# Routing and slot search of a mixture of experts put into one stage

## The chip, the cores and the metric

The kernel runs on one core of a Trainium2 chip. The metric is the device time of one launch in microseconds (us). The core has five engines with a queue of instructions each: TensorE (PE), VectorE (DVE), ScalarE (ACT), GpSimd (POOL) and SyncE (SP, which here issues DMAs only). They run side by side and wait for each other by semaphores.

## The reference

A small network of four layers, each with a residual and a layer norm: linear attention, a spectral layer, causal attention, and last a transformer layer with 8 experts. The change touches the routing of those experts. With T = 8192 tokens of 256 features, two experts per token and a capacity of 2560 slots per expert:

```
probs = softmax(x @ router_weight)            # 8192 x 8
top_p, top_i = top_k(probs, 2); top_p /= sum(top_p)
order = argsort(flat(top_i))                  # by expert, then by token
within = position in the expert's own list
keep = within < cap                           # cap = 2560
slot = expert * cap + within  -> token id, token row, weight
expert e: gelu(rows_e @ w1[e]) @ w2[e] * weight, added to the token's row
```

Tokens beyond the capacity are dropped, and slots that no token fills do nothing.

## The kernel before

One function per stage; each stage is a block of five instruction streams, and the next begins when all five streams have ended. The stages touched, in order:

`position_attention` (the last attention) goes over 8 turns of 8x128 tokens. At the end of each turn's tail ScalarE copies the logits of the turn (128 partitions x 8 x 8) out of PSUM (L1509) and SP stores them to DRAM (L1346). The last turn's copy closes the stage.

`route` loads the logits back in eight DMAs (L1733) and four constants behind them (L1734 to L1737). VectorE meanwhile fills `ones` and a tile of zeros (L1792, L1793). Then VectorE works on tiles of 128 partitions x 64 token tiles x 8 experts (512 columns): twice maximum, equality, first index (L1797 to L1804), then `chosen` (L1806). TensorE multiplies `chosen` with a triangle (places within a tile of 128 tokens) and with ones (tile counts), L1756 and L1757. VectorE scans the counts over the 64 tiles in six doubling steps (L1814 to L1818), forms base, place and value, and splits the value in two parts that bf16 can hold (L1819 to L1829). TensorE turns the parts so that a token tile lies on a partition (L1761) and turns base and end of each tile (L1768); ScalarE copies the turned parts to bf16 (L1779). `rank` and `bounds` go to DRAM (L1744, L1746). The token weights go to `xw`.

`slot_rows` loads both back, two experts side by side on 64 partitions each, and four constants (L1890 to L1896). It goes over 4 pairs of experts and 5 blocks of 512 slots. For each block POOL marks the slots beyond each tile's end (`beyond`, L1931), VectorE makes from it the mask of the tile that holds each slot (`within`, L1947), and TensorE picks by that mask the tile's table of 128 places for each of 128 slots (L1914, K = 64, two parts, 129 columns; the last column is the tile's first token). VectorE then compares the table with the place sought, with a sum as result (L1958), two chunks of 128 slots per PSUM bank, and copies the last column (L1963). There are 160 chunks in 80 uses of a bank, four banks in turn. After each pair four small instructions make the row numbers (L1977 to L1982); after the last, the rows go to DRAM (L1898).

`experts` loads three constants, the rows and the weights of expert 0 (L2062 to L2069). POOL gathers four times 128 rows per unit (L2099 to L2105), TensorE turns them (L2145), VectorE scales and splits them in a high and a low part (L2217, L2228, L2230) and also splits the weights of each expert. TensorE multiplies up (L2158) and down (L2172), 40 units in all. In TensorE's queue the turning of unit 1 stands ahead of the products of unit 0, so both units must be gathered before the first product. The order is written out in the loops, there is no planner.

## Time and profile before

| | us |
|---|---|
| median of 3 runs | 3351.65 (3351.07 to 3353.39) |
| profiled execution | 3349.64 |
| its span, first to last instruction | 3347.8 |
| VectorE busy, TensorE busy | 2471.8, 2826.6 |
| mean granted TensorE clock | 0.903 |

The page slices the span in 40 parts of 83.7 us and writes how busy each engine was in tenths. A timeline gives start and length of each instruction, or of a run of equal ones, and in brackets how long the engine was idle before it and what ended that. A granted clock of 0.50 is the lower of TensorE's two levels (1.2 GHz), 1.00 the upper (2.4 GHz).

### The profile page before, as it was taken

The numbers are of one execution on the slowest core, as the hardware profiler recorded it, in microseconds if no ns is written. First come the engines' busy times: TensorE is split into PE (matmuls) and PEld (weight loads), VectorE is DVE, ScalarE is ACT, GpSimd is POOL, SyncE is SP. The second block draws the span as 40 slices with busy tenths as digits, with TensorE's granted clock in tenths as the row PEclk, the third lists the DMA queues.
The fourth block names the chain that finished last, engine by engine and source line by source line (L and its number), as shares of the span: only waits on it lengthen the run. The fifth ranks groups of instructions, "written<-read, shape, count | busy, mean of one in ns | idle before, by whom it ended". The sixth has DMA issues, their size and how long they took to land. (4 is left out here: it accounts for less than half of the span.)

```text
span 3347.8 us, 47605 instructions
## 1 busy us (share of the span) xinstructions
PE 2826.6 (84%) x16804; PEld 1845.9 (55%) x16836; DVE 2471.8 (74%) x5355; ACT 1355.8 (40%) x2077; POOL 1443.6 (43%) x1584
## 2 busy tenths in 40 slices
PE   5888888769999999999956787534999999999992
PEld 2544544424444444444423555422889999999982
DVE  4888888768888888888717988757675666666663
ACT  2444444326666666666634444200221212222123
POOL 0223333312433432443338888613455555555434
PEclk8999999869999999999977777655999999999996
DMA  2222223274544454544211222221343343333226
GB/s 86 101 101 101 101 101 113 85 152 86 97 87 89 86 101 78 99 99 69 53 61 62 75 79 88 65 66 55 57 70 58 58 72 70 60 61 69 47 33 213
DMA packets 205407, 276.62 MB, mean 83 GB/s; under 512 B 39441, under 2 KB 162834, under 8 KB 201746
## 3 DMA queue, kind: packets, MB, share of 16 engines
q1 hardware_dynamic: 174450, 230.96, 26.7%
q0 software_dynamic: 30720, 42.62, 8.5%
q8 instruction: 134, 2.20, 0.3%
q14 instruction: 103, 0.84, 0.1%
HBM read 164.11 MB, written 109.40 MB: 82 GB/s over the span
## 5 line engine op out<-in xcount | busy, mean ns | idle before, releaser
L990 ACT ACTIVATE b_pt<-b_s 128x1024 f32<-128x1024 f32 (+3 forms) x768 | 603.7, 811 | 345.7 <-PE b_s L938 270.9
L1016 DVE TENSOR_REDUCE b_cmax<-b_ring 128x1 f32<-128x512 f32 (+2 forms) x704 | 464.6, 686 | 73.4 <-PE b_ring L895 54.1
L2200 ACT ACTIVATE e_hid<-e_h 128x512 f32<-128x512 f32 x320 | 192.0, 600 | 755.4 <-PE e_h L2158 722.4
L895 PE MATMUL b_ring<-b_aug_k,b_aug_q 108*128 108x512 bf16 (+3 forms) x1536 | 453.4, 336 | 44.1 <-DMA b_aug_k<-d_split 24.6
L2117 POOL DMA_INDIRECT d_rows_all<-e_out,e_row x160 | 264.8, 1655 | 287.1 <-DVE e_out L2262 250.5
L938 PE MATMUL b_s<-b_aug_q,b_aug_k 111*128 111x512 bf16 (+3 forms) x1280 | 382.1, 317 | 1.1 <-ACT b_pt L990 0.9
L2172 PE MATMUL e_o<-e_w_high,e_hid_high 128*128 128x256 f32 x1280 | 362.0, 283 | 0.0
L2172 PE MATMUL e_o<-e_w_low,e_hid_high 128*128 128x256 f32 x1280 | 361.6, 283 | 0.0
L2172 PE MATMUL e_o<-e_w_high,e_hid_low 128*128 128x256 f32 x1280 | 358.9, 280 | 0.0
L1124 POOL TENSOR_SCALAR_AFFINE_SELECT b_pt<-b_pt 128x512 f32<-128x512 f32 x256 | 162.6, 635 | 436.0 <-ACT b_pt L990 436.0
L1013 DVE CUSTOM_DVE_ANT_0 b_ring<-b_ring,b_mask_f 128x384 f32<-128x384 f32 (+1 forms) x512 | 314.7, 636 | 31.3 <-PE b_ring L895 25.4
L957 PE MATMUL b_av<-b_pt,b_v 128*32 128x512 f32 (+3 forms) x3072 | 327.3, 498 | 2.6 <-POOL b_pt L1124 2.6
L2262 DVE TENSOR_SCALAR e_out<-e_o,e_weight 128x256 f32<-128x256 f32 x160 | 70.0, 479 | 291.2 <-PE e_o L2172 291.1
L2158 PE MATMUL e_h<-e_xt_high,e_w_high 128*128 128x512 f32 x640 | 257.6, 402 | 0.0
L2158 PE MATMUL e_h<-e_xt_low,e_w_high 128*128 128x512 f32 x640 | 254.2, 397 | 0.0
L2158 PE MATMUL e_h<-e_xt_high,e_w_low 128*128 128x512 f32 x640 | 254.0, 397 | 0.0
L2172 PEld LDWEIGHTS e_o<-e_w_high,e_hid_low 128*128 128x128 f32 x1280 | 243.5, 190 | 0.0
L2230 DVE TENSOR_TENSOR e_hid_low<-e_hid,e_hid_high 128x512 fp32r<-128x512 f32 x320 | 223.0, 697 | 24.9 <-issue 1.3
L2172 PEld LDWEIGHTS e_o<-e_w_low,e_hid_high 128*128 128x128 f32 x1280 | 240.2, 188 | 1.7
L2172 PEld LDWEIGHTS e_o<-e_w_high,e_hid_high 128*128 128x128 f32 x1280 | 239.4, 187 | 1.8
L936 PE MATMUL b_s<-b_aug_q,b_aug_k 128*128 128x128 bf16 x1024 | 223.2, 222 | 1.0 <-ACT b_pt L990 0.8
L2105 POOL DMA_INDIRECT e_rows<-d_xw,e_token x160 | 182.9, 1143 | 70.2 <-issue 37.8
(241 smaller groups left out, 5637.4 us busy)
## 6 DMA issues: line engine op xcount, KB each, us to landing
d_split<-a_parts SPq DMA_DIRECT2D x64, 384.0 KB, 2.6
b_aug_q<-d_split SPq DMA_DIRECT2D x192, 128.0 KB, 4.3
b_aug_k<-d_split SPq DMA_DIRECT2D x192, 128.0 KB, 6.9
d_v<-a_vs SPq DMA_DIRECT2D x8, 2048.0 KB, 6.3
b_v<-d_v SPq DMA_DIRECT2D x16, 1024.0 KB, 10.6
e_w_full<-in_w SPq DMA_DIRECT2D x16, 1024.0 KB, 5.5
a_xt<-in_xT SPq DMA_DIRECT2D x8, 1024.0 KB, 7.1
a_xs<-in_x SPq DMA_DIRECT2D x8, 1024.0 KB, 5.4
```

What stands on the lines that cost most here:

```text
L895: mm = pe.matmul(own, q[0:SCORE_ROWS, hd, t * P:t * P + P], k[0:SCORE_ROWS, hd, 512 * kc:512 * kc + n_keys], start=n_keys > P, stop=not di ...
L936: mm = pe.matmul(s_bank[pair][:, hh, 0:P], keys, queries[:, 0:P], start=True, stop=True)
L938: mm = pe.matmul(s_bank[pair][:, hh, past:n], keys[0:ROWS], queries[0:ROWS, past:n], start=True, stop=True)
L957: mm = pe.matmul(av_bank[hh * VW:hh * VW + VW, lo - 512 * c:512], v[h % 2][:, j, g * G + hh, :], pt[:, k % 3, hh, 0:n], start=(j == 0), st ...
L990: act.activation(pt[:, k % 3, 2 * pair:2 * pair + 2, 0:n], s_bank[pair][:, :, 0:n], ACT.Exp).then_inc(exp_done.sem, 1)
L1013: dve.tensor_tensor_reduce(scores, scores, mask_f[:, 512 - n_keys:512], 1.0, -3e38, ALU.add, ALU.max, cmax[:, g, h0, t, kc:kc + 1]).then_i ...
L1016: dve.tensor_reduce(cmax[:, g, h0:h0 + heads, t, kc], by_head, AX.X, ALU.max).then_inc(ring_read.sem, 1)
L2117: pool.indirect_dma_start(rows_all, bass.IndirectOffsetOnAxis(ap=row[:, u % RING, a:a + 1], axis=0), out[:, u % 2, a, :], None, bounds_che ...
L2158: mm = pe.matmul(h_bank[n % H_BANKS][:, :], w[:, k, f * P:f * P + P], x[:, u % 2, k, :], start=(m == 0), stop=(m == len(terms) - 1))
L2172: mm = pe.matmul(o_bank[pair][:, (a % 2) * D:(a % 2) * D + D], h[:, u % 2, f, a * P:a * P + P], w[:, f, :], start=(m == 0), stop=(m == len ...
L2200: act.activation(hid[:, n % HID, :], h_bank[n % H_BANKS][:, :], ACT.Gelu).then_inc(gelu_done.sem, 1)
L2230: return dve.tensor_tensor(low, full, high, ALU.subtract)
```

## The change

`route` and `slot_rows` become one stage, `route_and_slots`. Logits, constants and the rows stay in SBUF tiles that live across the stages; the constants are loaded behind the second input load of `position_attention`. The tables hold differences between neighbouring tiles, and the mask only says which slots are at or behind a tile's start, so that a product over 64 tiles sums the differences up to the right tile; the ends are no longer needed. POOL makes the masks and the two memsets; the compare is done by VectorE (uses with even numbers, a count of places below the one sought) and ScalarE (odd numbers, a sum of signs). Expert 0's weights are loaded and split in this stage, by ScalarE and POOL. The order of the two count products is turned round, and the token weights are made after the tables' parts. The diff, cut to its core:

```diff
-        lg = sb("lg", [P, N, E8])
+        lg = logits[:].rearrange("p (s t) e -> p s t e", s=N)
...
+                for dst, src in later:
+                    sp.dma_start(dst, src).then_inc(later_in.sem, 16)
...
-                sp.wait_ge(l_copied.sem, l_copied.at(j))
-                sp.dma_start(logits[bass.ds(j, 1)].rearrange("o p s e -> p o (s e)"),
-                             lg[:].rearrange("p (o s) e -> p o (s e)", o=1)).then_inc(lg_out.sem, 16)
...
-                act.wait_ge(lg_out.sem, lg_out.at(j, -1))
-                act.activation(lg[:].rearrange("p s e -> p (s e)"), l_bank[:, 0:N * E8], ACT.Copy).then_inc(
-                    l_copied.sem, 1)
+                act.activation(lg[:, :, j, :], l_bank[:, 0:N * E8].rearrange("p (s e) -> p s e", s=N),
+                               ACT.Copy).then_inc(l_copied.sem, 1)
...
+        bank = [[psum("slots0"), count_bank[1]], [psum("slots1"), psum("slots2")]]
...
+        def uses():
+            n = 0
+            for i in range(PAIRS):
+                for b in range(BLOCKS):
+                    for k in range(2):
+                        for a in (0, 2):
+                            yield n, i, b, k, a, n % 2
+                            n += 1
...
+            sp.dma_start(w1_full[:], w1_src[0].rearrange("(c p) f -> p c f", p=P)).then_inc(w_in, 16)
+            sp.dma_start(w2_full[:], w2_src[0].rearrange("(c p) d -> p c d", p=P)).then_inc(w_in, 16)
+            sp.wait_ge(constants_set, 2)
             sp.dma_start(spare_rows.rearrange("(p n) d -> p (n d)", p=P), zero[:]).then_inc(stored, 16)
             sp.dma_start(xw[T:T + 1, :], zero[0:1, 0:DX]).then_inc(stored, 16)
+            sp.wait_ge(counts_done, 4)
             sp.dma_start(xw[0:T, D:DX].rearrange("(t p) e -> p t e", p=P), weight[:]).then_inc(stored, 16)
+            sp.wait_ge(stored, 3 * 16)
...
+            pe.wait_ge(constants_set, 1)
+            pe.wait_ge(choice_done, 1)
             flat = chosen[:].rearrange("p t e -> p (t e)")
 
             pe.matmul(count_bank[1][:, :], ones[:, :], flat, start=True, stop=True).then_inc(counted, 1)
+            pe.matmul(count_bank[0][:, :], tri[:, :], flat, start=True, stop=True).then_inc(counted, 1)
+            pe.wait_ge(counts_done, 1)
+            for i in range(PAIRS):
+                mm = pe.matmul(starts_bank[:, i:i + 1], base[:, 2 * i:2 * i + 2, :].rearrange("p e t -> p (e t)"),
+                               eye[:, 0:1], start=True, stop=True)
+            mm.then_inc(counts_turned, 1)
+            pe.wait_ge(counts_done, 2)
+            for part in range(2):
+                for i in range(PAIRS):
+                    mm = pe.transpose(turned_bank[part][:, i * P:i * P + P],
+                                      parts[:, part, 2 * i:2 * i + 2, :].rearrange("p e t -> p (e t)"), eye[:, :])
+                mm.then_inc(counts_turned, 1)
+            pe.wait_ge(table_done, 2)
+            pe.wait_ge(constants_set, 3)
+            for n, i, b, k, a, engine in uses():
+                if k == 0 and a == 0:
+                    pe.wait_ge(mask_done, i * BLOCKS + b + 1)
+                turn = n // 2
+                if turn >= 2:
+                    pe.wait_ge(read[engine], turn - 1)
+                half = slice(k * TILES, k * TILES + TILES)
+                for c in range(2):
+                    for part in range(2):
+                        mm = pe.matmul(bank[engine][turn % 2][:, c * W:c * W + W],
+                                       mask[half, (i * BLOCKS + b) % MASKS, (a + c) * P:(a + c) * P + P],
+                                       table[half, i, part, :], start=(part == 0), stop=(part == 1))
+                mm.then_inc(ready[engine], 1)
...
+            act.wait_ge(w_in, 2 * 16)
+            for k, (full, (high, low)) in enumerate(((w1_full, w_split[0]), (w2_full, w_split[1]))):
+                act.activation(high[:], full[:], ACT.Copy).then_inc(w_high, 1)
+            act.wait_ge(choice_done, 2)
             act.activation(e2[:], gap[:], ACT.Exp).then_inc(exp_done, 1)
+            for part in range(2):
+                act.wait_ge(counts_turned, part + 2)
+                act.activation(table[:, :, part, 0:P], turned_bank[part][:, :].rearrange("p (i n) -> p i n", n=P),
+                               ACT.Copy).then_inc(table_done, 1)
+            for n, i, b, k, a, engine in uses():
+                if engine == 1:
+                    turn = n // 2
+                    if turn % 4 == 0:
+                        act.drain()
+                    act.wait_ge(ready[1], turn + 1)
+                    if i >= 2 and b == 0 and k == 0:
+                        act.wait_ge(pair_read, i - 1)
+                    both = bank[1][turn % 2][:, 0:2 * W].rearrange("p (c n) -> p c n", c=2)
+                    for c in range(2):
+                        act.activation(junk_s[:, turn % 4 * 2 + c], both[:, c, 0:P], ACT.Sign, scale=-1.0,
+                                       bias=sign_bias[:, b * 4 + a + c:b * 4 + a + c + 1],
+                                       accum_out=signs[:, i % 2, k, b, c:c + 1])
+                    act.activation(tile[:, i % 2, k, b, a:a + 2], both[:, :, P], ACT.Copy).then_inc(read[1], 1)
+        @block.gpsimd
+        def _(pool):
+            pool.memset(ones[:], 1.0).then_inc(constants_set, 1)
+            pool.memset(zero[:], 0).then_inc(constants_set, 1)
+            pool.memset(table[:, :, 1, P:W], 0.0)
+            pool.tensor_copy(table[:, :, 0, P], first_tile[:]).then_inc(constants_set, 1)
+            for k, (full, (high, low)) in enumerate(((w1_full, w_split[0]), (w2_full, w_split[1]))):
+                pool.wait_ge(w_high, k + 1)
+                pool.tensor_tensor(low[:], full[:], high[:], ALU.subtract).then_inc(w_done, 1)
+            pool.wait_ge(counts_done, 3)
+            for i in range(PAIRS):
+                for b in range(BLOCKS):
+                    n = i * BLOCKS + b
+                    if n >= MASKS:
+                        for engine in range(2):
+                            pool.wait_ge(ready[engine], 2 * (n - MASKS + 1))
+                    pool.tensor_scalar(mask[:, n % MASKS, :], slot[:, b * BLOCK:b * BLOCK + BLOCK], starts[:, i:i + 1],
+                                       None, ALU.is_ge).then_inc(mask_done, 1)
+            pool.wait_ge(w_done, 2)
...
-            dve.memset(ones[:], 1.0).then_inc(ones_set, 1)
-            dve.memset(zero[:], 0).then_inc(zero_set, 1)
-            dve.wait_ge(loaded, (NT + 4) * 16)
...
+            dve.tensor_tensor(by_expert(base), scan[6][:], scan[0][:], ALU.subtract).then_inc(counts_done, 1)
+            dve.wait_ge(counted, 2)
+            dve.tensor_tensor(place[:].rearrange("p t e -> p (t e)"), count_bank[0][:, :],
+                              chosen[:].rearrange("p t e -> p (t e)"), ALU.add)
+            dve.drain()
+            step(dve.tensor_tensor(by_expert(value), place[:], by_expert(base), ALU.add))
             step(dve.tensor_copy(value_u[:], value[:]))
             step(dve.tensor_scalar(rest_u[:], value_u[:], P - 1, None, ALU.bitwise_and))
+            step(dve.tensor_copy(whole[:, 1], rest_u[:]))
+            step(dve.tensor_tensor(whole[:, 0], value[:], whole[:, 1], ALU.subtract))
+            dve.tensor_copy(parts[:, :, :, 0:1], whole[:, :, :, 0:1])
+            for part in range(2):
+                ins = dve.tensor_tensor(parts[:, part, :, 1:], whole[:, part, :, 1:], whole[:, part, :, :NTILE - 1],
+                                        ALU.subtract)
+            ins.then_inc(counts_done, 1)
+            dve.wait_ge(counts_turned, 1)
+            dve.tensor_copy(starts[:], starts_bank[:, 0:PAIRS]).then_inc(counts_done, 1)
+            dve.wait_ge(exp_done, 1)
+            step(dve.tensor_scalar(total[:], e2[:], 1.0, None, ALU.add))
+            step(dve.reciprocal(prob[:, 0, :], total[:]))
+            dve.tensor_tensor(prob[:, 1, :], prob[:, 0, :], e2[:], ALU.mult)
+            dve.drain()
             for k in range(2):
                 dve.tensor_tensor(pick[k][:], oh[k][:], wide(prob[:, k, :]), ALU.mult)
             dve.drain()
+            dve.tensor_tensor(weight[:], pick[0][:], pick[1][:], ALU.add).then_inc(counts_done, 1)
+            def rows_of(i):
+                dve.wait_ge(read[1], (i + 1) * BLOCKS * 2)
                 dve.drain()
+                dve.tensor_scalar(found[:, i % 2, :, :, 2:4], signs[:, i % 2], 0.5, P / 2, ALU.mult, ALU.add)
                 dve.drain()
+                mine = found[:, i % 2].rearrange("p k b a -> p k (b a)")
+                dve.scalar_tensor_tensor(none[:], mine, float(P), spare[:], ALU.is_equal, ALU.mult)
+                dve.tensor_tensor(row[:], mine, tile[:, i % 2].rearrange("p k b a -> p k (b a)"), ALU.add).then_inc(
+                    pair_read, 1)
                 dve.drain()
+                dve.tensor_tensor(row[:], row[:], none[:], ALU.add)
                 dve.drain()
+                dve.tensor_copy(rows[:, i * (2 * CHUNKS):(i + 1) * (2 * CHUNKS)], row[:].rearrange("p k c -> p (k c)"))
+            for n, i, b, k, a, engine in uses():
+                if engine == 0:
+                    turn = n // 2
+                    if turn % 4 == 0:
+                        dve.drain()
+                    dve.wait_ge(ready[0], turn + 1)
+                    both = bank[0][turn % 2][:, 0:2 * W].rearrange("p (c n) -> p c n", c=2)
+                    for c in range(2):
+                        dve.scalar_tensor_tensor(junk_v[:, turn % 4 * 2 + c], both[:, c, 0:P], place_c[:, b * 4 + a + c:b * 4 + a + c + 1],
+                                                 ones[:], ALU.is_lt, ALU.mult,
+                                                 accum_out=found[:, i % 2, k, b, a + c:a + c + 1])
+                    dve.tensor_copy(tile[:, i % 2, k, b, a:a + 2], both[:, :, P]).then_inc(read[0], 1)
+                    if i and b == 1 and k == 0:
+                        rows_of(i - 1)
+            rows_of(PAIRS - 1)
...
-            load_w1(0)
-            load_w2(0)
...
-                        sp.wait_ge(w1_split.sem, w1_split.at(i, k))
+                        if i or k:
+                            sp.wait_ge(w1_split.sem, w1_split.at(i, k - 1))
                         load_w1(i * 2 + k + 1)
-                        sp.wait_ge(w2_split.sem, w2_split.at(i, k))
+                        if i or k:
+                            sp.wait_ge(w2_split.sem, w2_split.at(i, k - 1))
                         load_w2(i * 2 + k + 1)
...
-                if u % BLOCKS == 0:
-                    pe.wait_ge(w1_split.sem, w1_split.at(i, e))
+                if u % BLOCKS == 0 and (i or e):
+                    pe.wait_ge(w1_split.sem, w1_split.at(i, e - 1))
...
-                    if b == 0:
+                    if b == 0 and (i or e):
...
-            split_w1(0, 0)
```

`later` is a list of eight constant tiles and their sources: triangle, iota, identity, tile starts, slot numbers (128x2560, 1.25 MB), places, sign biases, spares. `W` is 129, `MASKS` is 4. The identity constant of `experts` and its two layer-norm constants are still loaded there; the rows are not.

## Rows read from the trace of the kernel before

**Rows 1.** The page: TensorE's 40 slices, one costly group, one kind of DMA.
```profile
PE   5888888769999999999956787534999999999992
...
L2200 ACT ACTIVATE e_hid<-e_h 128x512 f32<-128x512 f32 x320 | 192.0, 600 | 755.4 <-PE e_h L2158 722.4
...
e_w_full<-in_w SPq DMA_DIRECT2D x16, 1024.0 KB, 5.5
```

**Rows 2.** By windows: length, busy us (instructions) per engine, PEclk, DMA share, GB/s.
```profile
2222.80:2235.80 13.00, 0.00 (x0) 0.00 (x0) 0.00 (x0) 0.00 (x0) 0.00 (x0) 0.50 0.53 150
2235.80:2313.30 77.50, 43.41 (x320) 26.91 (x320) 70.92 (x444) 0.00 (x0) 32.79 (x24) 0.50 0.00 1
...
2318.60:2341.50 22.90, 3.48 (x15) 3.08 (x16) 7.93 (x10) 0.00 (x0) 11.69 (x15) 0.50 0.56 182
2341.50:3300.00 958.50, 945.18 (x6067) 856.85 (x6065) 611.18 (x1103) 191.99 (x320) 476.85 (x386) 0.99 0.34 59
```

**Rows 3.** Timeline at the stretch's borders: start us, length us, instruction [idle before, releaser].
```profile
2179.98 0.22 ACT L1509 ACTIVATE c_lg<-c_l 128x64 f32<-128x64 f32 x1 [2.19 <-PE c_l L1421]
...
2183.43 4.33 DVE L1793 MEMSET r_zero<- 128x5120 f32 x1 [1.02 <-issue]
...
2191.85 0.69 DVE L1797 TENSOR_REDUCE r_best<-r_lg 128x64 f32<-128x512 f32 x1 [4.09 <-DMA r_first_token<-in_tile_start]
...
2341.61 0.78 PE L2158 MATMUL e_h<-e_xt_high,e_w_high 128*128 128x512 f32 x1
```

**Rows 4.** Timeline of the routing chain, VectorE and TensorE.
```profile
2200.26 0.69 DVE L1806 TENSOR_TENSOR r_chosen<-r_oh 128x512 f32<-128x512 f32 x1
...
2202.93 1.92 PE L1757 MATMUL r_count<-r_chosen,r_ones 128*128 128x512 f32 x2
...
2204.88 0.69 DVE L1814 COPY r_scan<-r_count 128x512 f32<-128x512 f32 x1 [2.36 <-PE r_count L1757]
...
2214.19 0.69 DVE L1829 TENSOR_TENSOR r_parts<-r_value,r_parts 128x512 f32<-128x512 f32 x1
...
2214.94 3.63 PE L1761 MATMUL r_turned<-r_eye,r_parts 128*64 128x128 f32 x16 [10.09 <-DVE r_parts L1829]
```

**Rows 5.** Groups by line and shape: count | busy us, mean ns | idle before.
```profile
L1307 POOL TENSOR_TENSOR c_prod<-c_qkv 128x1024 f32<-128x1024 f32 x16 | 37.3, 2365 | 0.0
...
L1931 POOL TENSOR_SCALAR s_beyond<-s_slot,s_ends 128x512 f32<-128x512 f32 x20 | 30.9, 1564 | 27.1 <-DVE s_within L1947 26.9 <-issue 0.2
...
L422 ACT ACT_TABLE_LOAD x21 | 26.9, 1283 | 1.4 <-issue 0.3
```

**Rows 6.** Timeline of the first stage, where POOL and VectorE meet.
```profile
626.55 1.27 POOL L643 TENSOR_TENSOR a_parts<-a_rest,a_parts 128x512 bf16<-128x512 f32 x1 [0.36 <-DVE a_parts L592]
626.88 1.49 DVE L512 SCALAR_TENSOR_TENSOR a_q_t<-a_e_t,a_r_t 128x512 f32<-128x512 f32 x1
```

**Rows 7.** One line's instructions: duration ns min/median/max, first and last start.
```profile
L1947 DVE SCALAR_TENSOR_TENSOR s_within<-s_slot,s_bounds,s_beyond x20: 743/752/1090, 2238.0 to 2306.5; 128x512 bf16<-128x512 f32 x20
```

**Rows 8.** Timeline of the slot search: TensorE's first block, two of VectorE's copies.
```profile
2239.12 1.46 PE L1914 MATMUL s_bank<-s_rank,s_within 64*128 64x129 bf16 x16 [16.63 <-DVE s_within L1947]
...
2241.07 0.15 DVE L1963 COPY s_tile<-s_bank 128x2 f32<-128x2 f32 x1
...
2241.68 0.15 DVE L1963 COPY s_tile<-s_bank 128x2 f32<-128x2 f32 x1
```

**Rows 9.** Timeline of ScalarE at the end of the stage before.
```profile
2166.47 4.04 ACT L1457 ACTIVATE c_n<-c_ha,c_shift,c_rstd 128x256 f32<-128x256 f32 x8 [13.36 <-POOL c_shift L1643]
```

**Rows 10.** Timeline from the search's last arithmetic into the experts' stage.
```profile
2312.38 0.20 DVE L1977 SCALAR_TENSOR_TENSOR s_none<-s_found,s_spare 128x40 f32<-128x40 f32 x1
...
2313.26 0.33 SPq L1898 DMA_DIRECT2D d_rows<-s_rows  x1
...
2318.62 0.19 POOL L2099 COPY e_row<-e_row_all 128x4 uint32<-128x4 uint32 x1 [22.44 <-DMA e_row_all<-d_rows]
...
2331.97 0.23 POOL L2102 TENSOR_SCALAR e_token<-e_row 128x4 uint32<-128x4 uint32 x1 [4.72 <-issue]
```

309 lines of the change are left out of this document (80 added, 229 removed).

## The prediction

> **What bounds the kernel now.** I read the page's 40 slices first, then the busy times by stage, and then the order of time around the stage borders. The slices show TensorE dense almost everywhere except in slices 26 to 28 [rows 1]. There two small stages stand between attention and the experts. In them nothing runs ahead of anything: routing is one chain on VectorE, then 13.0 us go by with no engine busy at all, then the slot search keeps VectorE busy for 70.9 of 77.5 us while ScalarE does nothing, and TensorE runs at the lower granted clock, 0.50. After that come 22.9 us in which the first rows are gathered; from then on TensorE is busy for 945 of 958 us at a granted 0.99 [rows 2]. So what is saved ahead of the first expert product moves everything behind it forward by as much, and nothing inside the expert stage can be gained: its rate is TensorE's. The stretch that counts runs from the last copy of logits at 2180.20 [rows 3] to the first expert product at 2341.61 [rows 3]. It is 161.4 us long and its whole order is changed. My sum places each step of the new order on the clock of this trace.
>
> **Handover to routing.** Now the last logits go to DRAM and come back in eight loads behind which four constants queue. VectorE's first reduction starts at 2191.85, 11.65 us after the copy [rows 3]. The new kernel keeps logits and constants in SBUF. What stays is the change of stage, for which I allow 0.5 us, and the pause of 1.02 us that VectorE showed after its first instruction of the stage [rows 3]: the first reduction comes at 2181.8, a gain of 10.05 us. The constants' own loads go out at the start of the attention stage, behind the second input load; they are some 2 MB in a queue that is used in part only, and I price them at 0 (5.5 us at worst, if an input load behind them came that much too late). The two memsets move from VectorE to POOL; they lay under the wait, so they give nothing. On POOL they run before the weights arrive; the long one, 4.33 us on VectorE [rows 3], could hold a VectorE instruction as a subtraction can, which stands in the upper bound of the term after next only.
>
> **Choice, counts, tables.** From the first reduction to the end of `chosen` VectorE now takes 9.1 us (2191.85 to 2200.95); this stays. The count that the scan needs is now the second product; ending 2204.85, it lets the scan start 3.9 us after `chosen`. It becomes the first, ready at about 2203.0: 1.8 us gained. From the scan's start to the end of the parts are 10.0 us (2204.88 to 2214.88) [rows 4]. Differences between tiles add one short copy and two subtractions of 0.69 us, 1.6 us with gaps. TensorE's turning of the starts lies under VectorE's next five instructions. So `chosen` to parts costs 13.7 instead of 13.9 us: the parts would be there at 2204.6.
>
> **The weight split put beside it.** The first expert's weights load at the stage's start, ScalarE makes the high parts and POOL subtracts 2 x (128x2048). A load of 1024 KB lands in about 5.5 us; both are in by 6.5 us or so, the high copies at 600 ns per 512 columns take about 2 us each [rows 1], and POOL starts at 8.5 us from the stage's start. One 128x1024 product of POOL takes 2.37 us [rows 5], so one subtraction takes about 4.7 us, two 9.5. They fall into the choice and the start of the scan. What that does to VectorE is to be seen here: `a_q_t`, which reads two SBUF tiles and takes 0.69 us elsewhere, started 0.33 us behind a POOL instruction of 1.27 us and took 1.49: it ended 0.55 us after POOL's [rows 6]. So it waited for all of it. Against it speaks `s_within`, also with two SBUF inputs: with POOL's one-input `s_beyond` beside it its worst is 1.09 us over 0.75 [rows 7], so an instruction of 1.56 us did not hold it for long. Bounds: 0, where VectorE happens to wait for TensorE or runs reductions, to 9.4 us, two whole subtractions (13.7 with the long memset). I take 8 us: POOL's subtraction has two inputs like the instruction that was waited for, and 1.4 of the 9.4 us pass under a reduction or copy with one input. Parts at 2212.6.
> The Trainium skill, page "SBUF — State Buffer", in its part on the ports, says that VectorE and GpSimd share a port pair as an exclusive lock, held for the whole instruction. By that rule the term is 9.4 us, with what the row of `s_within` shows it would be 3.
>
> **Search.** 8 turns at 0.227 us (16 took 3.63 [rows 4]), a table copy of 0.6 us (512 columns, [rows 1]) and hand-over make 2.7 us; the first use is filled 0.7 us later; VectorE first does the probabilities (3.5 us of small work from the same chain, beside POOL's masks), another 1 us: 2217. Now there are 80 uses of two chunks, all on VectorE. Afterwards a block of 512 slots has 2 uses on VectorE, 2 on ScalarE, one mask on POOL and 16 products on TensorE. Per block:
> VectorE: from the copy that ends one use to that of the next are 0.61 us [rows 8]. 1.22 us, plus the row arithmetic of a pair over five blocks, 0.25: 1.5.
> POOL: 1.56 [rows 5]. TensorE: 1.46 [rows 8], at the same 0.50.
> ScalarE: no row shows Sign with an accumulated sum. Eight activations of 256 columns with scale and bias took 4.04 us, 0.505 each; 128 columns fewer at 1.17 ns are 0.15 less [rows 9], which I round up to 0.40 for the sum's read. VectorE's copy of two columns takes 0.15 [rows 8]. 0.95 per use, 1.9 per block. From below it is 1.5 (the read free), from above 2.64: 0.36 for Sign without overlap, 0.2 for each read and 0.2 for the copy, as the logits copy of 64 columns takes 0.22 [rows 3].
> ScalarE is the slowest, so 20 blocks take 38, with drains 39 us, against 77.5 now. With two banks per engine and uses in strict turn a stall of one engine stops the other after two uses; VectorE's 1.2 us of row arithmetic fits in that. The search ends at 2256.0.
> The Trainium skill, page "ScalarE: Activation LUTs", rules for kernel authors, gives about 0.3 us and 0.83 ns per element for an ACTIVATE with a bias pointer. By it a Sign is 0.41 us, my 0.40 without any read; the sum would be near 2.2 per block and 44 us.
>
> **To the experts.** The last pair's arithmetic takes 0.88 us for four instructions now, from 2312.38 to the store at 2313.26 [rows 10], and gets one more with a drain: 1.3. Then now come a store of the rows, the change of stage and a load; POOL's first copy runs at 2318.62 [rows 10]. Afterwards 0.8 us are enough: 2258.1, 60.5 us earlier. From there to the first product 22.9 us pass, all of it gathering: units 0 and 1 are both gathered first. The token conversion of unit 1 waited until 2331.97, 4.7 us without a visible releaser [rows 10], while weights of the second expert loaded as a third load. In the new order there are only two loads, both issued early; I take 2 us off (0 to 2.7). VectorE's two splits leave its queue; they were hidden under the gather, so 0. Nothing else changes in 958 us.
>
> **Sum.** 10.05 (handover) + 0.2 (counts less differences) - 8 (weights) against the old path; then from the parts on 2212.6 to 2258.1 instead of 2214.88 to 2318.62; - 2. The gain is 60.5 + 2 = 62.5 us. The profiled execution took 3349.64 us (span 3347.8), so 3287.1; it lies 2.0 below the median of 3351.65, so the forecast is 3289 us.
>
> **Rivals.** First, that the weights cost nothing or POOL's masks set the pace: either takes 8 us off (8 of lock, or 1.56 for 1.95 in 20 blocks), both 16: 3273 to 3281. For it: the mild `s_within`, and that VectorE waits 2 us for TensorE in that time. Against: `a_q_t`.
> Second, that reading ScalarE's sum costs as much as an instruction: 2.64 per block, 53 us, 3303. For it: each small activation takes 0.2. Against: VectorE's read is hidden nearly whole.
> Third, the strict turn couples TensorE, VectorE and ScalarE in series, so that the search keeps its pace of 3.9 us per block: 77.5 for 39, 38 us more, 3327. Against: VectorE waits for nothing now with a single reader and four banks, the same number as later.
> Fourth, the one on the other side: each Sign and the plain copy behind it need different tables. A load takes 1.28 us [rows 5]; 40 uses with two loads are 103 us more, 3392, slower than before. It decides from 1.6 us extra per use (62.5 over 40). The rows speak against it: loads stand at Exp and Gelu lines only, though plain copies run between them. The Trainium skill, page "ScalarE: Activation LUTs", in the same rules, says that a switch costs about 2.7 us and is one of set, not of function; the load itself took 1.28 here.
>
> **Chances.** Forecast 0.47, first 0.25, second 0.20, third 0.05, fourth 0.03. The range runs from the first rival's end to past the second: 3273 to 3307. A kernel like this shows 0.2%, 7 us, as a difference. Faster by more: 0.96. Within: 0.01. Slower: 0.03.
>
> **What would show it.** VectorE's first reduction under 2 us after the last logits copy; a two-input VectorE instruction of the choice lengthened to 4 or 5 us with POOL's subtraction ending in it; ScalarE with hardly any idle time in the search and VectorE waiting for TensorE; 39 us from the first search to the last; the first expert product near 2279; the expert stage as long as now. Wrong it would be if ScalarE showed gaps or table loads in the search, or if the choice took 9 us.

## The result and the profile after

The changed kernel takes 3265.99 us (median, 3264.67 to 3266.95) where the kernel before takes 3352.52 in the same session: a ratio of 0.9742, 95% interval 0.9730 to 0.9754. The gain is 86.5 us; forecast were 62.5 us and 3289 us, with a range from 3273, so the time lies 7 us below the range.

The profiled execution took 3266.95 us with a span of 3265.2, 82.6 us less than the span before. The last copy of logits now ends at 2182.60 instead of 2180.20 [rows 3]; ahead of it the change only adds the constants' loads and takes away the stores of logits, and in the runs of the changed kernel and its variants the copy ends anywhere from 2177.5 to 2187.4. Why it moves so much is open. So I measure from that copy on: to the first expert product 90.3 us instead of 161.4 (71.1 less, where 62.5 were forecast), and from there to the end 992.3 instead of 1006.2 (13.9 less, where 0 was forecast).

First the page, with TensorE's 40 slices. Slices 26 to 28, which read 5, 3 and 4 tenths before [rows 1], now read 7, 4 and 6:

```profile
PE   5788888759999999999985787746999999999992
```

The timeline of the changed kernel, where it answers to [rows 3], [rows 4] and [rows 10]: start us, length us, instruction [idle before, releaser].

```profile
2182.38 0.22 ACT L1508 ACTIVATE k_logits<-c_l 128x64 f32<-128x64 f32 x1 [2.19 <-PE c_l L1421]
...
2182.90 0.69 DVE L1867 TENSOR_REDUCE r_best<-k_logits 128x64 f32<-128x512 f32 x1 [16.84 <-PEq L1207]
2183.01 4.36 POOL L1835 MEMSET r_zero<- 128x5120 f32 x1
...
2190.65 3.71 ACT L1809 ACTIVATE k_w_high<-k_w_full 128x2048 fp32r<-128x2048 f32 x2 [8.05 <-DMA k_w_full<-in_w]
2191.31 0.69 DVE L1876 TENSOR_TENSOR r_chosen<-r_oh 128x512 f32<-128x512 f32 x1
...
2192.64 9.48 POOL L1840 TENSOR_TENSOR k_w_low<-k_w_full,k_w_high 128x2048 fp32r<-128x2048 f32 x2 [5.08 <-ACT k_w_high L1809]
...
2194.23 0.69 DVE L1880 COPY r_scan<-r_count 128x512 f32<-128x512 f32 x1 [2.09 <-PE r_count L1776]
...
2194.99 2.19 DVE L1883 COPY r_scan<-r_scan 128x8 f32<-128x8 f32 x1
2197.09 0.67 DVE L1884 TENSOR_TENSOR r_scan<-r_scan 128x504 f32<-128x504 f32 x1
2197.84 4.31 DVE L1883 COPY r_scan<-r_scan 128x16 f32<-128x16 f32 x1
...
2212.30 1.97 PE L1786 MATMUL r_turned<-k_eye,r_parts 128*128 128x128 f32 x8 [3.47 <-DVE r_parts L1898]
2212.43 14.41 POOL L1849 TENSOR_SCALAR r_mask<-k_slot,r_starts 128x512 bf16<-128x512 f32 x9 [10.31 <-DVE r_starts L1902]
...
2213.43 1.29 DVE L1909 TENSOR_TENSOR r_pick<-r_oh,r_prob 128x512 f32<-128x512 f32 x2
...
2214.97 0.72 PE L1800 MATMUL r_slots<-r_table,r_mask 64*128 64x129 bf16 x5 [0.70 <-ACT r_table L1814]
...
2252.58 0.18 POOL L2051 COPY e_row<-k_rows 128x4 uint32<-128x4 uint32 x1 [7.81 <-DVEq L2157]
...
2272.93 0.78 PE L2110 MATMUL e_h<-e_xt_high,k_w_high 128*128 128x512 f32 x1
```

Read it from the top. The first reduction starts 0.30 us after the logits copy; the 9.1 us of the choice are unchanged and run beside POOL's long memset without a stretched instruction. Then POOL subtracts twice, 2192.6 to 2197.1 and 2197.1 to 2202.1. Two of VectorE's copies, of 8 and of 16 columns, last 2.19 and 4.31 us, and each ends with a subtraction. Below, this wait of VectorE for POOL's instruction is called the lock. POOL's masks, 1.56 us each from 2212.43 on, have one input, and VectorE's two products `pick` beside them still take 1.29 us for both.

One view shows the middle stage by windows (length, then busy us and count of TensorE, its weight loads, VectorE, ScalarE, POOL; clock, DMA share, GB/s), answering to [rows 2]: logits to parts, search, gather, experts.

```profile
2182.60:2212.25 29.65, 5.62 (x12) 2.95 (x12) 25.47 (x38) 3.86 (x3) 14.18 (x6) 0.50 0.40 159
2215.84:2250.99 35.15, 29.02 (x312) 19.59 (x307) 29.91 (x215) 32.48 (x200) 28.09 (x19) 0.50 0.12 10
...
2252.58:2272.93 20.35, 3.59 (x16) 3.19 (x17) 4.45 (x8) 1.28 (x1) 10.12 (x15) 0.50 0.49 160
2272.93:3231.00 958.07, 931.09 (x6066) 843.57 (x6064) 617.27 (x1145) 197.86 (x332) 484.21 (x403) 0.99 0.35 62
```

The search takes 35.2 us, from the first find to the last read, and ScalarE is its busiest engine with 32.5. All four engines share the work now, each for 28 to 32 us. TensorE still runs at the lower clock, 0.50, in all of the stretch, though it is busy for 29.02 of the search's 35.15 us now, so nothing that was gained here came from the clock.

In the forecast eight ScalarE activations, 4.04 us in all [rows 9], stood in for Sign. Its own line, by durations in ns (min/median/max), and the longest waits of the search:

```profile
L1827 ACT ACTIVATE r_junk_s<-r_slots,k_sign_bias x80: 357/368/384, 2216.1 to 2250.5; 128x128 f32<-128x128 f32 x80
L1827 ACT ACTIVATION_READ_ACCUMULATOR r_junk_s<-r_slots,k_sign_bias x80: 191/198/224, 2216.3 to 2250.7; 128x1 f32 x80
```

```profile
PEld r_slots L1800 <- ACT r_tile L1830: 12.0, 31, 0.6
ACT r_junk_s L1827 <- PE r_slots L1800: 2.5, 4, 1.1
```

A read of 0.2 us stands behind each Sign, yet the next Sign starts 0.36 us after the one before: all but nothing of the read is seen. Two Signs and the copy are 0.76 us of ScalarE's own; a use really takes 35.15 / 40 = 0.88. The 31 waits of TensorE's weight load for ScalarE's copy say where the rest is: with two banks the next product can't be made before the copy has released its bank (tested below, e7).

The last part of the gain is in code that was not touched. In the expert stage a unit (512 slots of one expert) takes 23.28 us instead of 23.62 (medians of the times between first up products), and from the first up product to the end of the last down product are 931.1 us instead of 945.1: all of the 13.9 us. Of the kernel before, the first down product of a unit and the transposes that follow its last one:

```profile
2602.99 0.28 PE L2172 MATMUL e_o<-e_w_high,e_hid_high 128*128 128x256 f32 x1
...
2614.50 1.03 PE L2145 MATMUL e_t<-e_eye,e_rows 128*128 128x128 f32 x8
```

and of the changed kernel:

```profile
2600.37 0.28 PE L2124 MATMUL e_o<-k_w_high,e_hid_high 128*128 128x256 f32 x1
...
2611.58 1.04 PE L2097 MATMUL e_t<-e_eye,e_rows 128*128 128x128 f32 x8
```

96 products take 11.51 us from the first start to the transposes before, and 11.21 after, with TensorE dense and at a granted clock of 1.00 both times. That is 3 ns a product, 3840 times. Below, "up" and "down" are the median times from the first to the last start of a unit's 48 up and 96 down products: 11.08 and 11.40 us before, 11.05 and 11.09 after.

### The profile page after: what moved, and what is told of

It reads as the page before. It is cut to its first block and busy times, and to the rows that moved or that the text cites. A ratio compares the mean times of both kernels' runs of the same rounds, so it can differ in the third digit from the quotient of the medians.

```text
span 3265.2 us, 47454 instructions
## 1 busy us (share of the span) xinstructions
PE 2787.1 (85%) x16772; PEld 1818.1 (56%) x16804; DVE 2429.3 (74%) x5126; ACT 1390.5 (43%) x2277; POOL 1456.3 (45%) x1586
## 5 line engine op out<-in xcount | busy, mean ns | idle before, releaser
L2124 PE MATMUL e_o<-k_w_high,e_hid_high 128*128 128x256 f32 x1280 | 357.5, 279 | 0.0
L2124 PE MATMUL e_o<-k_w_low,e_hid_high 128*128 128x256 f32 x1280 | 357.4, 279 | 0.0
L2124 PE MATMUL e_o<-k_w_high,e_hid_low 128*128 128x256 f32 x1280 | 357.4, 279 | 0.0
L2110 PE MATMUL e_h<-e_xt_high,k_w_high 128*128 128x512 f32 x640 | 257.2, 402 | 0.0
L2110 PE MATMUL e_h<-e_xt_low,k_w_high 128*128 128x512 f32 x640 | 253.6, 396 | 0.0
L2110 PE MATMUL e_h<-e_xt_high,k_w_low 128*128 128x512 f32 x640 | 253.3, 396 | 0.0
L2124 PEld LDWEIGHTS e_o<-k_w_high,e_hid_high 128*128 128x128 f32 x1280 | 240.6, 188 | 1.8
L2124 PEld LDWEIGHTS e_o<-k_w_low,e_hid_high 128*128 128x128 f32 x1280 | 240.5, 188 | 1.6
L2124 PEld LDWEIGHTS e_o<-k_w_high,e_hid_low 128*128 128x128 f32 x1280 | 240.6, 188 | 0.0
```

The lines of the kernel that those rows point to most:

```text
L2110: mm = pe.matmul(h_bank[n % H_BANKS][:, :], w[:, k, f * P:f * P + P], x[:, u % 2, k, :], start=(m == 0), stop=(m == len(terms) - 1))
L2124: mm = pe.matmul(o_bank[pair][:, (a % 2) * D:(a % 2) * D + D], h[:, u % 2, f, a * P:a * P + P], w[:, f, :], start=(m == 0), stop=(m == len ...
```

## The experiments

Two theories stood at the start for the expert stage: that the places of tiles in SBUF changed the pace (A, called R for two of the runs), and that something else of the change did (B), such as the stage's own instructions, since the waits and loads of the first weights are gone from its queues (W). Times of single runs carry the 10 us of spread ahead of the logits copy, so most verdicts below rest on stretches within a run.

### Where tiles stand

**e1**: the kernel before, `pad = sb("pad", [P, 80])` ahead of `w1_full` in the experts.

> The kernel before, with an unused tile of 320 bytes ahead of the experts' weight tiles, so that the weights start on a multiple of 512 bytes as in the changed kernel (they started at 192 bytes past one); everything behind them moves by 320 bytes too. Theory A: the down products read the weights as the moving operand, and their pitch depends on where these start in SBUF: a unit takes 23.28 us instead of 23.62, the expert stage is 13 us shorter and the time 3339 us. Theory B: the 0.34 us per unit come from something else that the change brought (what runs ahead, the code, another queue): a unit stays at 23.62 and the time at 3352.

Measured: 3353.51 us against 3351.88, ratio 1.0003 (0.9993 to 1.0012), unit 23.62. **e2**: the changed kernel, `pad = kept("pad", [P, 48])` ahead of the weights.

> The changed kernel with an unused tile of 192 bytes ahead of the weight tiles, which puts them at 192 bytes past a multiple of 512, as they were before. Theory A (address of the moving weights): a unit takes 23.62 us again and the time rises by 13 us to 3279. Theory B (anything else of the change): 23.28 us and 3266.

Measured: 3265.14, unit 23.28. Moving all tiles together changes nothing in either kernel, so the absolute address doesn't make the difference between the two kernels, and theory A as these two expectations put it fell. **e3**: the changed kernel, `pad = sb("pad", [P, 8])` ahead of `rows`, so that the weights stay and the tiles behind move by 32 bytes.

> The changed kernel with an unused tile of 32 bytes ahead of the gathered rows, so that rows, turned inputs and hidden tiles start on multiples of 64 bytes (now 32 past one); the weights stay. If the address of the operand that is loaded as weights, or that of the up products' moving input, matters too, a unit falls below 23.28 us (0.05 us per unit would be 2 us); if only the down products' moving weights count, 23.28 and 3266 stay.

Measured: 3272.92 (4.8 us of the rise lie ahead of the end of the logits copy), unit 23.32. That looks like nothing until the unit is split: down went back to 11.39, within 0.01 of the kernel before, while up fell to 10.79, below both. So relative places count. Two runs then moved only the small tiles whose place differs between the kernels. **e5**, in the kernel before:

```diff
-        eye = sb("eye", [P, P])
-        ln_w = sb("ln_w", [P, DC])
-        ln_b = sb("ln_b", [P, DC])
         w1_full = sb("w1_full", [P, DC, FFN])
...
         row_all = sb("row_all", [P, EXPERTS * CHUNKS], U32)
+        eye = sb("eye", [P, P])
+        ln_w = sb("ln_w", [P, DC])
+        ln_b = sb("ln_b", [P, DC])
```

> The kernel before with one edit: the identity and the two norm tiles of the expert stage stand behind the row numbers instead of ahead of the weights, so that every distance between the weights and the tiles that follow them (rows, turned and hidden halves) is that of the changed kernel; instructions, queues and waits stay. Theory R (the distance in SBUF between the moving weights and the stationary hidden halves sets the pace of the down products, 0.120 against 0.1167 us): a unit takes 23.28 us instead of 23.61, 40 units give 13 us, the time is 3339 us and the pitch of a down product is 0.1167 us. Theory W (the expert stage is quicker by its own instructions: the waits on the first weights and their loads are gone from its queues): a unit stays at 23.61 us and the time at 3352 us.

and **e6**, in the changed kernel, the reverse (`small = (kept("e_eye", ...), kept("ln_w", ...), kept("ln_b", ...))` ahead of the weights).

> The changed kernel with the identity and the norm tiles of the expert stage allocated ahead of the weights, as in the kernel before, and nothing else. Theory R: a unit takes 23.61 us instead of 23.28, the stage gives back 13 us and the time is about 3279 us. Theory W: a unit stays at 23.28 us and the time at 3266 us.

Measured: e5 has a unit of 23.28 and down products in 11.09 us, e6 a unit of 23.62 and 11.40. From the first expert product to the end e5 takes 992.0 us and e6 1005.3, where the kernel before takes 1006.2 and the changed one 992.3: the places of these tiles carry 13 to 14 us, the whole of what the expert stage gave. Of e5, the same two places as above:

```profile
2610.75 0.28 PE L2172 MATMUL e_o<-e_w_high,e_hid_high 128*128 128x256 f32 x1
...
2621.96 1.03 PE L2145 MATMUL e_t<-e_eye,e_rows 128*128 128x128 f32 x8
```

11.21 us in the kernel before, whose instructions are untouched: that places set the pace (R) is shown in both directions, and the rival (W) falls. The times, 3346.8 against 3354.66 and 3284.92, moved 8 and 19 us instead of 13; the rest is the spread ahead of the stage. Four more runs of the changed kernel put unused bytes ahead of `rows` and ahead of `hid`; the two numbers of a run's name are the bytes by which turned rows and hidden tiles move away from the weights.

> The changed kernel with unused room of 32 bytes ahead of the gathered rows and 32 bytes more ahead of the hidden tiles: xt stands 32 bytes further from the weights (as in the run where 32 bytes were put ahead of the rows: 48 up products in 10.79 us) and the hidden halves 64 bytes (in that run 32 bytes: 96 down products in 11.39 us; without room: 11.05 and 11.09). Theory R1 (each kind of product depends on its own distance between its two operands alone, and the down products' good distances are every 64 bytes): up 10.79, down 11.09, a unit 23.02 us, time 3256 us. Theory R2 (up depends on its own distance, but down's good distance is not periodic in 64 bytes): up 10.79, down 11.4, unit 23.32. Theory R3 (what changed in that run was not the distance of xt): up 11.05.

> The changed kernel, xt 64 bytes and hidden halves 128 bytes further from the weights. So far, by shift: up products (48) 11.05 us at 0, 10.79 at 32; down products (96) 11.09 at 0, 11.39 at 32, 11.24 at 64, and 11.40 at -576. Theory A (a period of 64 bytes for up, 128 for down): up 11.05, down 11.09, a unit 23.28. Theory B (a longer period, with each pitch changing in steps): other values for either; up at or below 10.79 with down between 11.1 and 11.4 gives a unit of 22.9 to 23.3 us.

> The same with 128 and 288 bytes. Theory A: up 11.05 (128 is two periods), down 11.39 (288 is 32 beyond a period). Theory B: other values; distance from the weights' halves to the hidden halves is then a multiple of 512 bytes, from the first weights' to the turned rows' 352 beyond one.

> The same with 288 and 448 bytes: the distance from the weights to the turned rows is a multiple of 512 bytes, that to the hidden halves 160 beyond one, as in the kernel before. Theory A: up 10.79 (288 is 32 beyond a period), down 11.24 (448 is 64 beyond one). Theory C (the period is 512 bytes): down 11.40 as in the kernel before, whose distance is 160 beyond a multiple of 512 too; up has no reading yet.

They took 3265.27, 3268.58, 3278.82 and 3262.34 us. In e12 up is 10.77 and down 11.24, where R1 had 11.09 and R2 11.4. Periods of 64 bytes for up and 128 for down (theory A of e13 to e15) fit e14, miss e13 by 0.06 and fail in e15, where down is 11.40 and not 11.24, as theory C had it. The last two runs left the hidden tiles where they are and moved the turned rows 96 bytes nearer by declaring `weight` behind `xt_high, xt_low` instead of ahead of `token`. This is **e18** in the changed kernel, **e17** in the combination described further down.

> The changed kernel with that tile moved and nothing else. Theory A: up 10.79 and down 11.09 us, a unit 23.02, time 3255 to 3257 us, 10.4 us less than the changed kernel. Theory F: 3266 us.

Theory A as put there fell: up stayed at 11.04, the unit at 23.27, and the time was 3268.41 us. All readings together, with the distance in bytes from the high weights of a product to the other tile that it reads (turned rows in the up products, hidden halves in the down products):

| runs | turned rows less w1, modulo 256 | up us | hidden less w2, modulo 256 | down us |
|---|---|---|---|---|
| before, e1, e6 | 160 | 11.08 | 160 | 11.40 |
| after, e2, e5 | 224 | 11.05 | 224 | 11.09 to 11.10 |
| e17, e18 | 128 | 11.04 | 224 | 11.09 |
| e3 | 0 | 10.79 | 0 | 11.39 |
| e12 | 0 | 10.77 | 32 | 11.24 |
| e13 | 32 | 11.04 | 96 | 11.15 |
| e14 | 96 | 11.05 | 0 | 11.38 |
| e15 | 0 | 10.78 | 160 | 11.40 |

Periods of 64 and 128 bytes are excluded: e18 against e3 for up, e12 against the kernel before for down (both 32 modulo 128, 11.24 against 11.40). A period of 256 fits all readings to 0.02 us: the distances 54432 and 55456 (before and e15), or 55040 and 55296 (e3 and e14), give the same down time. It was found after the fact, so it is a fit and not a test. For the down products the absolute place of the hidden tiles is excluded: they stand in the same place modulo 256 in e2 and e15, with 11.10 and 11.40. For the up time of 10.8 it isn't: the three runs that show it have the turned rows in the same place modulo 256 as well as at the distance 0, so no run tells the two apart. Why the products mind is open, and a layout with 0 for up and 224 for down, 23.0 us a unit by the table, wasn't tried.

### The lock of POOL's subtraction

**e4**: POOL's two subtractions left out and zeros written by ScalarE instead; the low parts of expert 0's weights are missing.

> The changed kernel without POOL's two subtractions for expert 0; ScalarE writes zeros in place of the low parts (so expert 0's low parts are left out). Theory lock: the scan's first two copies, 2.19 and 4.31 us in the changed kernel, take 0.17 and 0.18, the parts are there 6.1 us earlier and the first expert product comes 6 us earlier. Rival: the copies were long for another reason (a bank of PSUM just read, instruction fetch), and they stay at 2 and 4 us.

Measured: 3261.25 us. Logits copy to first expert product are 84.0 us instead of 90.3, so the lock is the cause and the rival falls. From the start of the scan's first copy to the start of the first instruction that writes the parts (in short, scan to parts) are 10.52 us instead of 16.66. The scan's six copies of e4, then of the changed kernel, in ns:

```profile
L1881 DVE COPY r_scan<-r_scan x6: 171/188/295, 2196.5 to 2200.5; 128x8 f32<-128x8 f32 x1, 128x16 f32<-128x16 f32 x1, 128x32 f32<-128x32 f32 x1, 128x64 f32<-128x64 f32 x1
```

```profile
L1883 DVE COPY r_scan<-r_scan x6: 181/260/4310, 2195.0 to 2205.2; 128x8 f32<-128x8 f32 x1, 128x16 f32<-128x16 f32 x1, 128x32 f32<-128x32 f32 x1, 128x64 f32<-128x64 f32 x1
```

The lock costs 6.1 us of the 9.5 us of subtraction: 1.6 us pass under VectorE's wait for the count, the rest under the one copy that reads PSUM and the add that starts with the second subtraction. **e8**: each subtraction in eight of 128x256.

> The changed kernel with each of POOL's two subtractions of 128x2048 made as eight of 128x256. Theory L (VectorE's one-input copies of the scan wait for the whole instruction of POOL, 2.0 and 4.1 us in the changed kernel): a copy waits at most one piece, some 0.6 us, the two long copies shrink to under 0.8 us each but more of the scan's copies can be held; the lock falls from 6.1 to 1 to 3 us. Theory N (the copies are slow because two engines read SBUF at once): the sum of the copies' extra time stays at about 6 us.

Measured: 3268.03; scan to parts 15.17, a lock of 4.6 us. Both named theories are off. Each copy waits for one piece only (0.42 to 0.66 us, no long one is left), so the wait ends with POOL's instruction. But the pieces last 15.2 us in all instead of 9.5, and they hold later instructions too: the last two adds by 0.5 us each, `base`, `value`, a conversion and the masking of the rest by 0.4 us each. A piece takes 0.72 us while VectorE waits or reads PSUM, and 1.2 us where it alternates with the scan's copies and adds, which fits POOL waiting for VectorE as well.

### The search

**e7**: `turned_bank` 1 and 0 join the two bank lists, `turn % 2` becomes `turn % 3`, and TensorE waits for the use before the last two.

> The changed kernel with three PSUM banks instead of two for each of the two searching engines (a turned bank added to each), so that TensorE can stand two uses ahead. Theory H (a use costs 0.88 us instead of the 0.75 that ScalarE itself works, because with two banks the next product starts only after the copy has released its bank): the handshake goes, a use costs 0.75 to 0.79 us, the search takes 30.5 to 32 us instead of 35.1 (POOL's mask of 1.59 us per two uses of an engine is its next bound) and the time falls by 3.5 to 4.5 us. Theory P (the pace is set by POOL's masks or by the products themselves): the search stays within 1 us of 35.1.

Measured: 3266.72; search 32.8 us, 2.35 less. The time as a whole doesn't show it, since the logits copy ended 3.3 us later than in the changed kernel. TensorE's waits for ScalarE's copy, 12.0 us in 31 before, become:

```profile
PEld r_slots L1800 <- ACT r_tile L1830: 4.3, 12, 0.5
PEld r_turned L1800 <- ACT r_tile L1830: 2.3, 5, 0.7
PEld r_slots L1800 <- POOL r_mask L1849: 1.2, 2, 0.9
```

Theory H is right on the cause and 1 us short on the amount: a use is 0.82 us, and the masks (20 times 1.56, 31.2 us) begin to end waits. **e9**: every use on VectorE, `bank` with four entries for it, the reads and Signs of ScalarE gone.

> The changed kernel with the whole search on VectorE (ScalarE takes no use, the four PSUM banks are all VectorE's, POOL's masks as they are). A use of VectorE starts 0.61 us after the one before in both kernels, so 80 uses take 49 to 50 us instead of 35.8. Theory S (sharing the search with ScalarE is what shortens it, whatever ScalarE's reads cost): first find to last 49 to 50 us, time about 3280 us. Theory M (the masks on POOL, taken off VectorE, are what shortens it and ScalarE adds little): the search stays under 42 us and the time under 3273 us.

Measured: 3290.95; 56.0 us from first find to last read, against 35.2. By windows:

```profile
2218.93:2274.71 55.78, 45.43 (x312) 26.59 (x307) 53.22 (x410) 0.00 (x0) 28.21 (x19) 0.50 0.08 6
```

VectorE is full with 53.2 us, and theory M falls. I had left out of the 49 to 50 us the drain that each block of four uses ends with (2.62 instead of 2.44 us a block) and 1.2 us of row arithmetic for each of three pairs. In the kernel before, first find to last read are 71.8 us (2240.53 to 2312.28); the 77.5 of [rows 2] hold the first masks and the last row arithmetic too. So of the 36.6 us that the search lost, 15.7 came from taking the masks off VectorE (71.8 to 56.0) and 20.9 from the second reader (56.0 to 35.2).

### The handovers

**e10**: the eight constants loaded on SP at the start of the routing stage, with waits for them; at its end `sp.dma_start(rows_d, rows[:])` and in the experts `(row_all, rows_d)` behind the other loads, POOL waiting for it.

> The changed kernel with two handovers as before: the eight constants of the routing stage are loaded at its start and waited for by VectorE, TensorE, POOL and ScalarE, and the row numbers go through DRAM between routing and experts (a tile for them stands behind the output tile, so that no other tile moves). The logits stay in SBUF. Theory D (waits for transfers between stages were most of the gain apart from the search): the first reduction comes 5 to 7 us after the last logits instead of 0.3 us, the first row numbers on POOL 5.0 to 5.4 us after the last row arithmetic instead of 0.4; the time is 9.5 to 12 us up, 3276 to 3278 us. Theory C (a load at the start is covered by something else): under 2 us at the first place and a time under 3273 us.

Measured: 3281.67. The rows' way through DRAM costs what was forecast: 5.47 us to POOL's first copy instead of 0.37, of which 1.75 come back in a shorter gather (18.6 us). The constants cost more than I had said, 9.14 us to the first reduction instead of 0.30; eight issues on SP alone are 3.7 us. Theory D is right on the waits, short on their size, and theory C falls. Without these loads in the attention stage the logits copy ended at 2185.10, no earlier than in other runs, so no cost of loading them there can be seen. The lock shows something more:

```profile
2202.55 9.41 POOL L1843 TENSOR_TENSOR k_w_low<-k_w_full,k_w_high 128x2048 fp32r<-128x2048 f32 x2 [8.04 <-ACT k_w_high L1811]
2202.65 4.95 DVE L1880 TENSOR_TENSOR r_chosen<-r_oh 128x512 f32<-128x512 f32 x1
2207.52 4.52 DVE L1881 TENSOR_TENSOR r_gap<-r_best 128x64 f32<-128x64 f32 x1
```

Counted from the logits copy, VectorE is 8.8 us later and the subtractions are 7.4 us later, and so they now fall on `chosen` and `gap`, both with two inputs of SBUF, 4.95 and 4.52 us instead of 0.69 and 0.22. Scan to parts is back at 10.50, chosen to scan 9.32 instead of 2.92: the lock moved and cost 6.4 instead of 6.1 us.

### Putting it together

**e11**: the first weights still loaded early, but split as before, `split_w1(0, 0)` on VectorE at the start of the expert stage and `split_w2` in its first unit; ScalarE's copies and POOL's subtractions are gone from routing.

> The changed kernel with the first expert's weights still loaded in the routing stage but split as before: by VectorE at the start of the expert stage and in its first unit, while the first gather runs. Theory L (POOL's subtractions hold VectorE's scan for 6.1 us): scan to parts falls from 16.66 to 10.5 us. The split of 3.5 us on VectorE lies inside the 9 us that the gather takes, but it stretched POOL's issues there from 1.0 to 1.6 and 2.1 us before, so 0.5 to 1.7 us come back between the first row numbers and the first expert product. Time 4.4 to 5.6 us less than the changed kernel, 3260.5 to 3262 us. Theory G (an early split is worth more than its lock): the expert stage's start gives back 6 us or more and the time is at or above 3266 us.

Measured: 3257.77. Scan to parts 10.51, and 1.83 us come back in the gather:

```profile
2244.13 1.23 DVE L2172 CAST k_w_high<-k_w_full 128x2048 fp32r<-128x2048 f32 x1 [3.21 <-DMA e_ln_b<-in_ln_b]
2244.43 1.81 POOL L2049 DMA_INDIRECT e_rows<-d_xw,e_token  x1 [0.30 <-issue]
2245.43 2.29 DVE L2174 TENSOR_TENSOR k_w_low<-k_w_full,k_w_high 128x2048 fp32r<-128x2048 f32 x1
2246.55 2.05 POOL L2049 DMA_INDIRECT e_rows<-d_xw,e_token  x1 [0.30 <-issue]
...
2248.91 1.00 POOL L2049 DMA_INDIRECT e_rows<-d_xw,e_token  x1 [0.30 <-issue]
```

Here VectorE holds POOL: issues beside the split take 1.8 and 2.1 us, the one after it 1.0. Theory L holds for the scan and nearly for the gather, where it had 0.5 to 1.7 us come back, and theory G falls. (This run's logits copy ended at 2177.73, 4.9 us earlier than in the changed kernel, so that much of its time is luck.) **e16**: e11 and e7, and `dve.wait_ge(consts.sem, ...)` behind the first split instead of ahead of it.

> The changed kernel with the two edits that gained, and one more: VectorE splits the first expert's weights at the start of the expert stage (scan to parts 10.5 instead of 16.66 us), three PSUM banks per searching engine (search 33.5 instead of 35.8 us), and VectorE's wait for the expert stage's constants stands behind that first split instead of ahead of it. The split then begins 3.2 us earlier and ends before POOL's second gather issue. Theory L: issues of 1.0 us again, gather to first product 20.3 to 20.8 us instead of 22.2 of the run with VectorE's split; from logits copy to first expert product 81.5 to 83 us instead of 90.3, and the time 3257 to 3259 us with the changed kernel at 3266. Theory G: the split's place makes no difference to POOL (22.2 us), 83.5 to 84.5 us and 3259 to 3261 us.

Measured: 3259.95; logits copy to first expert product 82.5 us instead of 90.3, the gather 21.1: 1.1 of the 1.8 us is back, so the split's place does count, but less than theory L had (20.3 to 20.8); the split now holds POOL's token conversion (1.27 us instead of 0.23) and the first issue (2.53 instead of 1.32). **e17** adds the moved tile of e18:

> The kernel of the run before (three banks, VectorE splits the first weights ahead of its wait for the constants) with one more edit: the tile of the routing weights (80 bytes, 96 with its rounding) stands behind the turned rows instead of ahead of the gathered rows. xt comes 96 bytes nearer to the weights, so that its distance is a multiple of 64 bytes, and the hidden halves stay where they are. Theory A (up products are cheapest at a distance that is a multiple of 64 bytes: 10.79 us at shifts of 32 and 288, 11.05 at 0, 64 and 128; down products keep 11.09 because the hidden halves do not move): a unit takes 23.02 us instead of 23.28, 40 units give 10.4 us, and the time is 3248 to 3251 us, a ratio of 0.969 to 0.970 to the kernel before. Theory F (the up products' gain came from the hidden tiles' or rows' place, not from this distance): a unit stays at 23.28 us and the time at 3260 us.

Measured: 3258.34 us (3255.79 to 3258.87), ratio 0.9713 (0.9699 to 0.9726), against 3268.41 (3266.29 to 3274.7) for e18 in the same session, with no overlap. So three banks and VectorE's split are worth some 8 to 10 us over the changed kernel, 7.5 of them seen in the stretch; the moved tile is worth nothing. That is theory F's number, but by the table for another reason: the distance of the turned rows is 128 there and not 0, modulo 256.

## Why the prediction missed

The forecast's gain was 20.1 us short of the 82.6 of the spans. The stretch gave 8.6 more, the expert stage 13.9, and the copy of logits came 2.4 later.

1. "Nothing else changes in 958 us" and "nothing inside the expert stage can be gained" are where the prediction failed, and this is the largest miss. The stage's products are the same, but the change moves the identity and the norm tiles from ahead of the weights to behind them, and 54432 bytes between hidden halves and weights become 55008. I read the products' rate as TensorE's; e5 and e6 show that 13 to 14 us of it were the layout's, a term that I had put at nothing. No rival had it. Without this term the time would be 3280 us, within the range.
2. Search: 39 us forecast, 35.2 measured. ScalarE was rightly named the bound, at 1.76 us a block and not 1.95. The term of wrong size was ScalarE's own time for a use: Sign with its sum is 0.36 and not 0.40, the copy 0.06 in sequence and not 0.15, together 0.76 a use and not 0.95; the handshake of two banks, which I took as free, cost 0.12 a use, of which a third bank takes 0.06 away (e7). By the estimate from the Trainium skill, page "ScalarE: Activation LUTs", rules for kernel authors, a Sign would take 0.41 us and the search 44; the rows say 0.368 and 35.2. The second rival (2.64 a block) falls with the same rows; ScalarE loads no table in the search, so the fourth falls. The third would have shown in a pace of 3.9 us a block.
3. The lock: 8 us forecast, 6.1 measured (e4). The mechanism is as put: VectorE's instruction waits for the end of POOL's. The rule in the Trainium skill, page "SBUF — State Buffer", on the ports, an exclusive lock for the whole instruction, is borne out for a subtraction of 4.7 us by three pairs of rows (scan copies, `chosen`, `gap`), and by those of e11 in the other direction. For POOL's masks of 1.56 us it isn't: `pick`, which reads two SBUF tiles, started 1.0 us behind the start of a mask and took no longer than alone, as `s_within` had hinted [rows 7]. That the long memset might hold VectorE was in the upper bound only; it didn't: every instruction beside it took its 0.69 us. What I had wrong is which instruction pays: the choice was over when POOL began, and small copies paid.
4. Differences: 1.6 us forecast, 1.9 measured: without the lock (e4) the scan's start to the end of the parts takes 11.9 us against 10.0. The two instructions that write or read in expert order, `base` and `value`, last 1.03 and 1.04 us instead of 0.69.
5. Gather: 2 us off were forecast and 2.6 measured, but this is right by luck. I took them from the wait of unit 1's token conversion, which fell from 4.72 to 3.92 us only, and put VectorE's splits at 0, as hidden. They weren't: in the kernel before they held two of POOL's gather issues, which take 1.00 us each in the changed kernel, and gave 1.7 of the 2.6 us:

```profile
2322.59 1.23 DVE L2228 CAST e_w_high<-e_w_full 128x2048 fp32r<-128x2048 f32 x1 [9.36 <-DMA e_w_full<-in_w]
...
2323.07 1.61 POOL L2105 DMA_INDIRECT e_rows<-d_xw,e_token  x1 [0.30 <-issue]
...
2323.89 2.29 DVE L2230 TENSOR_TENSOR e_w_low<-e_w_full,e_w_high 128x2048 fp32r<-128x2048 f32 x1
...
2324.99 2.06 POOL L2105 DMA_INDIRECT e_rows<-d_xw,e_token  x1 [0.30 <-issue]
```

6. Handover: 10.05 forecast, 11.35 measured: the pause of 1.02 us [rows 3] isn't there when VectorE's first instruction is the reduction. Choice (9.1) and count (2.2 us from `chosen` to the scan, 2.1 forecast) hold. Parts to first product 2.72, forecast 2.7; to the first use 3.6, forecast 4.4. Row arithmetic 1.2 against 1.3, from there to POOL 0.37 against 0.8.

So the first rival's number, 3273 to 3281, came nearest, but not by its reasons: the weights weren't free, and the masks set no pace.

## What to carry to other kernels

Where TensorE is dense for a thousand microseconds, 3 ns a product are 13 us: when a change adds, drops or reorders tiles, compare the pitch of untouched products before and after, and try a few small pads. When long subtractions go to POOL beside a critical chain of VectorE, count each as a wait of VectorE, even where VectorE only copies 8 columns, and ask first whether the work has another place: here it cost 6.1 us on POOL and 1.8 us on VectorE during the gather. POOL's memset and its masks with one input cost the chain next to nothing. With two buffers between a producer and a reader that work in turn, the reader's release stands on the path; a third bank took 2.35 us off here.

## What the runs showed of the hardware

- The pace of dense products at a granted clock of 1.00 depends on where their tiles stand in SBUF: 10.77 to 10.79 or 11.04 to 11.08 us for 48 products of 512 columns, 11.09 to 11.40 us for 96 of 256 columns. For the latter it is the place of the two operands to each other. Moving everything together (by 192 or 320 bytes) changed nothing in the two layouts where it was tried (e1, e2).
- A POOL subtraction of 4.5 to 5.0 us holds copies and two-input instructions of VectorE that start behind it, down to one of 8 columns. A copy from PSUM (2194.23) wasn't held, and POOL's memset of 4.36 us held nothing. POOL's masks (1.56 us, one input) did not hold `pick`. In the other direction, beside VectorE's copy and subtraction of 2048 columns, POOL's DMA issues take 1.6 to 2.5 us instead of 1.0 to 1.3, and beside the copy a conversion of 4 columns takes 1.27 instead of 0.23 (e16).
- Cutting a POOL subtraction of 2048 columns into eight made it slower, 15.2 us for 9.5, beside the same VectorE work.
- ScalarE's read of an accumulated sum lasts 0.198 us and costs next to nothing in sequence: Sign follows Sign in 0.36 us.
